# One merged change to a two-block transformer kernel: shared expert in the router, another summation of the last stage's rows, another form of its router, halved normalisation items and unused products at the attention starts

**Trace summary.** How to read it: one execution, slowest core, us unless ns; L and a number is a source line. 1 busy time by engine, 2 the same in 40 slices (tenths; PEclk the granted TensorE clock), 3 DMA queues, 4 the chain that set the end, 5 groups by cost and what they waited for, 6 DMA issues and landing times. The chain is left out here.

```text
span 2098.9 us, 32585 instructions
## 1 busy us (share of the span) xinstructions
PE 1811.1 (86%) x12025; PEld 650.5 (31%) x12025; DVE 1473.1 (70%) x3104; ACT 1105.9 (53%) x1381; POOL 635.4 (30%) x771
## 2 busy tenths in 40 slices
PE   6446799999999999999499968888888888886989
PEld 3113233333333333333233312111211211113556
DVE  5876666667666666663344589999999999973633
ACT  4302245454444444445224238888887888884432
POOL 0032454544544454432025003303302500000152
PEclk9767799999999999999799969999999999998799
DMA  4000000000000000000021101211211121103114
GB/s 129 0 1 1 1 14 29 23 22 22 22 22 22 22 22 32 23 27 27 20 108 66 46 1 63 96 43 42 93 62 52 72 69 46 42 23 105 61 34 137
DMA packets 62331, 91.58 MB, mean 44 GB/s; under 512 B 21636, under 2 KB 38276, under 8 KB 62044
## 3 DMA queue, kind: packets, MB, share of 16 engines
q1 hardware_dynamic: 60604, 85.81, 12.0%
q0 software_dynamic: 1280, 2.62, 0.4%
q10 hardware_dynamic: 288, 1.05, 0.1%
HBM read 46.10 MB, written 38.51 MB: 40 GB/s over the span
## 5 line engine op out<-in xcount | busy, mean ns | idle before, releaser
L1634 DVE TENSOR_REDUCE h_m_half<-h_ps_max 128x1 f32<-128x512 f32 x1024 | 637.0, 683 | 35.1 <-PE h_ps_max L1343 31.5
L1519 ACT ACTIVATE h_P<-h_ps_st 128x1024 f32<-128x1024 f32 x512 | 497.8, 1023 | 86.6 <-PE h_ps_st L1359 84.0
L986 ACT ACTIVATE l_P<-l_ps_st 128x1024 f32<-128x1024 f32 (+3 forms) x384 | 306.9, 809 | 289.9 <-PE l_ps_st L841 288.8
L841 PE MATMUL l_ps_st<-l_Q,l_K 64*128 64x512 f32 (+3 forms) x1536 | 328.9, 508 | 2.2 <-DMA l_Q<-l_m_row 2.2
L1075 DVE CUSTOM_DVE_ANT_0 l_masked<-l_ps_t,l_mask 128x384 bf16<-128x384 f32 (+3 forms) x512 | 230.3, 487 | 78.6 <-PE l_ps_t L799 77.1
L1343 PE MATMUL h_ps_max<-h_K,h_Q 48*128 48x512 bf16 x1024 | 204.0, 395 | 80.4 <-DVE h_m_half L1634 77.8
L1369 PE MATMUL h_ps_o<-h_P,h_V 128*9 128x512 f32 x2048 | 268.6, 596 | 0.7 <-ACT h_P L1519 0.5
L1078 DVE TENSOR_REDUCE l_m_half<-l_ps_t 128x1 f32<-128x512 f32 x256 | 164.9, 686 | 97.1 <-PE l_ps_t L799 97.0
L1035 POOL TENSOR_SCALAR_AFFINE_SELECT l_P<-l_P 128x256 f32<-128x256 f32 x256 | 103.3, 408 | 379.1 <-ACT l_P L986 378.6
L1359 PE MATMUL h_ps_st<-h_Q,h_K 51*128 51x512 bf16 x1024 | 168.1, 380 | 15.4 <-ACT h_P L1519 11.2
L1343 PEld LDWEIGHTS h_ps_max<-h_K,h_Q 48*128 48x128 bf16 x1024 | 49.3, 93 | 404.7 <-DVE h_m_half L1634 387.7
(11 more groups left out here) (395 smaller groups left out, 2210.7 us busy)
## 6 DMA issues: line engine op xcount, KB each, us to landing
sums<-l_o SPq DMA_DIRECT2D x15, 512.0 KB
sums<-h_o SPq DMA_DIRECT2D x15, 512.0 KB, 2.6
h_K<-k_parts SPq DMA_DIRECT2D x32, 192.0 KB
h_Q<-q_parts SPq DMA_DIRECT2D x32, 192.0 KB
y_rows<-zero SPq DMA_DIRECT2D x8, 512.0 KB, 4.9
h_b<-h_a SPq DMA_DIRECT2D x32, 128.0 KB, 2.0
c_W<-in_W SPq DMA_DIRECT2D x16, 256.0 KB, 5.6
c_back<-y_rows SPq DMA_DIRECT2D x16, 256.0 KB, 5.3
```

What stands on the lines that cost most here:

```text
L841: last = pe.matmul(ps_st[x % 2][:, a, 0:w], K[n // NG % 2][rows, kt * 128:(kt + 1) * 128], Q[n % NQ][rows, c, p, q0 - c * CH:q0 - c * CH + ...
L986: act.activation(P[e % PR][:, :, 0:w], ps_st[slot["s", n, i, p] % 2][:, :, 0:w], ACT.Exp, scale=0.125).then_inc(consumed, 1)
L1519: act.activation(P[e % PR][:, :, :], ps_st[x % 2][:, :, :], ACT.Exp, scale=1.0 / 12.0).then_inc(consumed, 1)
L1634: dve.tensor_reduce(m_half[:, half, 2 * p + a, qt:qt + 1], ps_max[:, t % NB, :], AX.X, ALU.max, negate=True)\
```

**Old kernel.**

| what | us |
|---|---|
| median of 3 runs (lowest, highest) | 2093.67 (2092.78, 2094.29) |
| the profiled execution's own time | 2100.58 |
| its span | 2098.9 |
| TensorE busy (matmuls) | 1811.1, 86% of the span |
| VectorE (DVE) busy | 1473.1, 70% |
| ScalarE (ACT) busy | 1105.9, 53% |
| GpSimd (POOL) busy | 635.4, 30% |

**Computes.**

```python
h = _layernorm(x) * (1 + ca) + sa
x = x + ga * _L0_attn_ref(h, ...)          # recurrent mixer
h = _layernorm(x) * (1 + cb) + sb
x = x + gb * _L0_ffn_ref(h, ...)           # latent attention, then gated experts
...
x = x + ga * _L1_attn_ref(h, ...)          # 16 heads of 8 channels
h = _layernorm(x) * (1 + cb) + sb
x = x + gb * _L1_ffn_ref(h, ...)           # capacity experts

# in _L0_ffn_ref
xn = _rmsnorm(x, w_ln2)
shared = _experts(xn, sWg, sWu, sWd)       # silu(x Wg) * (x Wu), then Wd; inner width 64
logits = xn @ Wgate + expert_bias          # softmax, top 2, normalised to comb
routed = einsum('ne,nec->nc', comb, _experts(xn, Wg, Wu, Wd))

# in _L1_ffn_ref
logits = xf @ Wr                           # softmax, top 2, normalised to scores
# each expert takes its first 320 tokens; a token over that gets gelu(xf fw1 + fb1) fw2 + fb2
h = gelu(xf[idx] @ W1[e] + b1[e]); y = y.at[idx].add((h @ W2[e] + b2[e]) * w_e)
```

**Change tried.**

- `rmsnorm`: two of the four squares go from ScalarE to VectorE, and TensorE takes the batches in the order 0, 2, 1, 3.
- Latent attention: 18 products that nobody reads (`idle_products`, 128 columns, into the accumulator `ps_o`) stand ahead of the fourth item of its start, and two behind each item up to the first scores.
- Head attention: each item of the normalisation of batches 2 and 3 is split in two halves that stand behind successive maxima; unused products stand behind the other maxima, twelve of them ahead of the first turn, and two behind each of the next eight maxima. The bias product goes to `ps_o`, which is cleared afterwards.
- Shared expert: its products, activation and gating go to the router, two chunks side by side on 64 columns each. The gated experts keep four steps per chunk and one more down-product with 64 rows behind the fourth.
- Last router: eight products of 512 tokens with 32 columns of weights (eight used), evicted by ScalarE and transposed in eight pieces.
- Last sum: the two rows of a token are added by GpSimd and VectorE in turn, and TensorE transposes the sum; a partition now reads four neighbouring rows.

```diff
 
         @block.scalar
         def _(act):
-            for b in range(B):
+            for b in range(2):
                 act.activation(sq[:, batch(b)], src[:, batch(b)], ACT.Square).then_inc(squared, 1)
             act.wait_ge(meansq, B)
             act.activation(rows[:, :], ps[:, 0:128], ACT.Sqrt, bias=S.eps[:, 0:1]).then_inc(root, 1)
 
         @block.tensor
         def _(pe):
-            for b in range(B):
-                pe.wait_ge(squared, b + 1)
+            for b in (0, 2, 1, 3):
+                if b < 2:
+                    pe.wait_ge(squared, b + 1)
+                else:
...
                 mean_rows(pe, S, ps, sq, b).then_inc(meansq, 1)
             pe.wait_ge(inverted, 1)
...
@@ -308,6 +311,8 @@
 
         @block.vector
         def _(dve):
+            for b in range(2, B):
+                dve.tensor_tensor(sq[:, batch(b)], src[:, batch(b)], src[:, batch(b)], ALU.mult).then_inc(squared_dve, 1)
             dve.wait_ge(root, 1)
...
@@ -912,11 +917,18 @@
             pe.wait_ge(scaled, B)
             pe.wait_ge(cleared, 2)
             pe.wait_ge(ones_set, B)
+            def idle_products(count):
+                for _ in range(count):
+                    pe.matmul(ps_o[:, 0:128], S.ident[:, :], W.cos[:, 0:128], start=True, stop=True)
+
+            idle_products(18)
             for u in range(3, TURN_FROM):
                 emit(u)
+                idle_products(2)
             turn(0)
             for u in range(TURN_FROM, SCORES_FROM):
                 emit(u)
+                idle_products(2)
...
     NORM = [(x, b) for x in ("center", "rows", "spread") for b in (2, 3)]
-    NORM_AT = {4 * (k // 2) + k % 2: x for k, x in enumerate(NORM)}
+    NORM_AT = {2 * k: x for k, x in enumerate(NORM)}
...
-            def normalise(kind, b):
+            def normalise(kind, b, half):
                 to = free_slot(item[kind, b])[:, :, :].rearrange("p a c -> p (a c)")
+                pieces = range(2 * half, 2 * half + 2)
                 if kind == "center":
-                    last = center_batch(pe, S, to, b)
+                    last = center_batch(pe, S, to, b, (half,))
                 elif kind == "rows":
                     pe.wait_ge(squared, b - 1)
-                    last = batch_rows(pe, S, to, sq[b % 2])
+                    last = batch_rows(pe, S, to, sq[b % 2], pieces)
                 else:
                     pe.wait_ge(row_inverted, b - 1)
-                    last = batch_spread(pe, S, to, rows[b % 2])
-                last.then_inc(st_ready, 1)
+                    last = batch_spread(pe, S, to, rows[b % 2], pieces)
+                if half:
+                    last.then_inc(st_ready, 1)
+
+            def idle_products(count):
+                for _ in range(count):
+                    pe.matmul(ps_o[:, 0:128], S.ident[:, :], W.cos[:, 0:128], start=True, stop=True)
 
...
             pe.wait_ge(W.loaded, 16 * W.count)
-            pe.matmul(ps_max[:, 0, 0:1], Wo[:, 0, :], bv[:, 0:1], start=True, stop=True).then_inc(bias_made, 1)
-            pe.wait_ge(cleared, 1 + 2)
+            pe.matmul(ps_o[:, 0:1], Wo[:, 0, :], bv[:, 0:1], start=True, stop=True).then_inc(bias_made, 1)
             for u in range(HALF):
                 maxima(0, u)
+                if u == 0:
+                    pe.wait_ge(cleared, 1)
                 if u in NORM_AT:
-                    normalise(*NORM_AT[u])
+                    normalise(*NORM_AT[u], 0)
+                elif u - 1 in NORM_AT:
+                    normalise(*NORM_AT[u - 1], 1)
+                else:
+                    idle_products(2)
+            idle_products(12)
             turn(0)
             for u in range(HALF, HALF + LEAD):
                 maxima(0, u)
+                idle_products(2)
...
-            dve.memset(ps_o[:, :], 0.0).then_inc(cleared, 1)
             dve.wait_ge(W.loaded, 16 * W.count)
             dve.wait_ge(bias_made, 1)
-            dve.tensor_tensor(bo[:, 0:1], ps_max[:, 0, 0:1], S.vec("Wo_b"), ALU.add).then_inc(cleared, 1)
-            dve.wait_ge(cleared, 2)
-            dve.tensor_scalar(bo[:, :], S.mod[:, 1, 2, :], bo[:, 0:1], None, ALU.mult).then_inc(cleared, 1)
+            dve.tensor_tensor(bo[:, 0:1], ps_o[:, 0:1], S.vec("Wo_b"), ALU.add).then_inc(bias_read, 1)
+            dve.wait_ge(bias_read, 1)
+            dve.memset(ps_o[:, :], 0.0).then_inc(cleared, 1)
+            dve.tensor_scalar(bo[:, :], S.mod[:, 1, 2, :], bo[:, 0:1], None, ALU.mult).then_inc(bias_read, 1)
...
-                    if n == 0 and u - 2 in NORM_AT:
-                        normalise(*NORM_AT[u - 2])
+                    if n == 0 and u - 3 in NORM_AT:
+                        normalise(*NORM_AT[u - 3])
...
-    W.count = 3
+    W.count = 5
...
+    sp.dma_start(S.gated.sWg[:, :], A["sWg"][0]).then_inc(W.loaded, 16)
+    sp.dma_start(S.gated.sWu[:, :], A["sWu"][0]).then_inc(W.loaded, 16)
...
+        sh_act, sh_up = [[sb(f"{x}{i}", [128, CH]) for i in range(2)] for x in ("sh_act", "sh_up")]
+        sh_made, sh_moved, sh_multiplied = sem("sh_made"), sem("sh_moved"), sem("sh_multiplied")
...
         @block.gpsimd
         def _(pool):
-            pool.memset(S.gated.Wg[:, X // 2, 64:128], 0.0).then_inc(S.gated.padded, 1)
-            pool.memset(S.gated.Wu[:, X // 2, 64:128], 0.0).then_inc(S.gated.padded, 1)
-            pool.wait_ge(S.gated.padded, 2)
-            pool.memset(S.gated.Wd[64:128, X // 2, :], 0.0).then_inc(S.gated.padded, 1)
+            for k in range(NS2):
+                pool.wait_ge(sh_moved, 2 * k + 2)
+                pool.tensor_tensor(GW.shared[:, k, :], sh_act[k % 2][:, :], sh_up[k % 2][:, :], ALU.mult).then_inc(sh_multiplied, 1)
+            pool.wait_ge(GW.loaded, 16 * GW.count)
+            pool.tensor_copy(GW.pick_b[:, :, :], GW.pick[:, :, :])
 
         @block.tensor
         def _(pe):
@@ -1716,6 +1748,14 @@
                     pe.wait_ge(kept_across, k // 4 + 1)
                 last = pe.transpose(ps[:, k, :], across[:, k * 128:(k + 1) * 128], S.ident[:, :])
             last.then_inc(made, 1)
+            for k in range(NS2):
+                for i, w in enumerate((GW.sWg, GW.sWu)):
+                    if k >= 2:
+                        pe.wait_ge(sh_moved, 2 * (k - 2) + i + 1)
+                    for a in range(2):
+                        last = pe.matmul((ps_s, ps_x)[k % 2][64 * a:64 * a + 64, i, :], w[:, :], src[:, (2 * k + a) * CH:(2 * k + a + 1) * CH],
+                                         start=True, stop=True)
+                    last.then_inc(sh_made, 1)
             pe.wait_ge(weighed, 1)
             for q in range(B):
                 if q >= 2:
...
                 act.activation(across[:, c * CH:(c + 1) * CH], ps_x[:, c, :], ACT.Identity).then_inc(kept_across, 1)
+            def move_shared(k):
+                if k >= 2:
+                    act.wait_ge(sh_multiplied, k - 1)
+                for i, (to, f) in enumerate(((sh_act, ACT.Silu), (sh_up, ACT.Identity))):
+                    act.wait_ge(sh_made, 2 * k + i + 1)
+                    act.activation(to[k % 2][:, :], (ps_s, ps_x)[k % 2][:, i, :], f).then_inc(sh_moved, 1)
+
+            move_shared(0)
+            move_shared(1)
             act.wait_ge(diff, 1)
             act.activation(e2[:, :], e2[:, :], ACT.Exp).then_inc(exped, 1)
...
-    for c in range(2):
+def center_batch(pe, S, ps, b, halves=range(2)):
+
+    for c in halves:
         last = pe.matmul(ps[:, c * CH:(c + 1) * CH], S.center[:, :], S.xT[:, batch(b, c)], start=True, stop=True)
...
-    for k in range(4):
+def batch_rows(pe, S, ps, sq, pieces=range(4)):
+
+    for k in pieces:
         for c in range(2):
...
-def batch_spread(pe, S, ps, rows):
-
-    for k in range(4):
+def batch_spread(pe, S, ps, rows, pieces=range(4)):
+
...
 
-    NP = X // 2 + 1
...
 
     W = S.gated = State()
     W.Wg, W.Wu, W.Wd = sb("Wg", [D, NP, 128]), sb("Wu", [D, NP, 128]), sb("Wd", [128, NP, D])
-    W.pick = sb("pick", [3 * X, NP - 1, 128])
-    W.loaded, W.padded = semaphore(nc, ctx, "g_loaded"), semaphore(nc, ctx, "g_padded")
+    W.sWg, W.sWu, W.sWd = sb("sWg", [D, 64]), sb("sWu", [D, 64]), sb("sWd", [128, D])
+    W.shared = sb("shared", [128, N // CH // 2, CH])
+    W.pick, W.pick_b = sb("pick", [3 * X, NP, 128]), sb("pick_b", [3 * X, NP, 128], BF16)
+    W.loaded = semaphore(nc, ctx, "g_loaded")
...
 
-    W, NP = S.gated, X // 2 + 1
+    W = S.gated
     for to, x in ((W.Wg, "Wg"), (W.Wu, "Wu")):
-        sp.dma_start(to[:, 0:NP - 1, :].rearrange("p n (a i) -> p (n a) i", a=2), A[x].rearrange("e d i -> d e i")).then_inc(W.loaded, 16)
-    sp.dma_start(W.Wd[:, 0:NP - 1, :], A["Wd"].rearrange("(n a) i d -> (a i) n d", a=2)).then_inc(W.loaded, 16)
-    for to, x in ((W.Wg[:, NP - 1, 0:64], "sWg"), (W.Wu[:, NP - 1, 0:64], "sWu"), (W.Wd[0:64, NP - 1, :], "sWd")):
-        sp.dma_start(to, A[x][0]).then_inc(W.loaded, 16)
+        sp.dma_start(to[:, :, :].rearrange("p n (a i) -> p (n a) i", a=2), A[x].rearrange("e d i -> d e i")).then_inc(W.loaded, 16)
```

(103 more changed lines are left out.)

12 lines of the change are left out of this document (4 added, 8 removed).

**Outcome.** Faster: a run takes 1.3% less time than it did.

| kernel | median us (lowest, highest) | ratio to before, 95% interval | profiled span us | mean granted clock |
|---|---|---|---|---|
| before | 2093.98 (2092.78, 2094.58) | 1 | 2098.9 | 0.943 |
| after | 2066.24 (2064.51, 2067.39) | 0.9871 [0.9859, 0.9884] | 2065.7 | 0.957 |

The change makes the kernel 27.7 us faster by the medians; by the ratio it is 27.0 us (0.0129 of 2093.5 us), with an interval of 24 to 30 us. The times are those of undisturbed executions; one of 2209.9 us, at a granted clock of 0.823 with the old sum put back, is left out. The two spans differ by 33.2 us. The 5.5 us too many lie in the profile of before, which holds a stall that a second profile of the same kernel doesn't have (experiment 12). It cuts both kernels at the same events.

What follows compares the result with a forecast made beforehand. The prediction took six places, each bound differently (TensorE throughout the gated experts, landing loads at the end), with gains adding: 13 + 1 + 7.5 + 5.5 + 2 + 4 = 33 us, cut to 31, giving 2062 us, range 2050 to 2075.

Steps and rivals of the forecast that it cites:

- new waits: Whole kernel: some of the 33 us summed gain should be lost to new waits, so 31 us.
- Shared expert: Gated experts and router: two up-products fewer in eight chunks save 17 us, 4 us charged in the router, 13 us net.
- Squares on two engines: Normalisation (`rmsnorm`): squares shared by two engines save 1 us more.
- Last router: Last router: 14.01 us of narrow products become 3.64 us plus about 3 us of eviction and transposes, 7.5 us gained.
- End: Last sum: 14.52 us of TensorE summation shrinks, the landing of loads takes over as the limit, 5.5 us gained.
- Latent beginning: Start of latent attention: unused products should raise the clock sooner, though the 18 outlast their gap; 2 us credited.
- Head beginning: Start of head attention: unused products should raise the clock sooner and halved items keep VectorE fed; 4 us credited.
- The way to a slower kernel: Attention beginnings: about 86 unused products never raise the clock, adding 38 us against 27 gained, about 2105 us; chance 0.02 slower.

Runs made afterwards that it cites:

- experiment 12: The kernel before, unchanged, profiled once more: 2094.92 us, profiled span 2093.2 us.

**Why the prediction was right, and which of its terms were not.**

The prediction gave 2062 us, 31 us faster; measured were 2066.2 us and 27 us. The main cause stands: TensorE has less to do in the two stages where it sets the pace. The shared expert's up-products left the gated experts, whose stretch fell from 144.0 to 132.2 us (TensorE was busy for 139.9 of the 144.0), and the last router's 14.0 us of narrow products became 3.5 us and a few transposes, its stretch falling from 73.1 to 64.0 us. Put back alone, the first cost 9.8 us and the second 8.2 us. The unused products at the attention beginnings (6.7 us when taken away) and the new last sum with its loads (2.3 us) make up the rest; the four add up to 27.0 us, each known to 3 or 4 us. The terms themselves were less good than their sum: the shared expert, the end, the heads and the squares were priced too high, the latent beginning and the last router a little too low, and 2 us were taken off for new waits that were not named. That the total came within 5 us is in part luck.

- **Shared expert: predicted 17 us in the experts less 4 in the router, 13 net. Measured: 11.8 in the experts, 0.7 behind the router, less 2.8 in it, 9.7 net.** Two sizes were off. The two up-products were priced at 1.1 us each, the length of a row; in a full sequence the next product starts 0.86 us after the one before, so the rows overlap and the pair was worth 1.7 us. And the remaining down-product, now with 64 rows of weights, cost about 0.4 us more per chunk than one with 128: padding it with zeros to 128 rows took 2.95 us off the experts. By these two figures the eight chunks would have gained 10.6 us; put back alone they lost 10.9, and the rest of the 11.8 is not explained. The loss in the router, charged to an overhang of TensorE and ScalarE, has another cause: VectorE's operations with GpSimd's multiplications, and a cast, beside them took 0.71 to 1.45 us in place of 0.29 to 0.43. With the multiplications moved behind VectorE's chain the router's stretch fell from 18.4 to 15.4 us. TensorE's shared products, priced at 14.6 us at half clock, ran at full clock, a pair every 0.86 us and 7.1 us in all, wholly within its wait. So there was no overhang of TensorE, and that the 4 us charged for it come near the 2.8 us lost is luck.
- **Squares on two engines: predicted 1 us.** Not seen: the stretch took 25.8 and 27.3 us in two profiles of the kernel before and 25.9 to 27.6 us with the change. From the first square to the square root it was 5.9 us before and 6.1 with the change: TensorE's sums of the squares, 4.8 and 4.9 us long, start right behind the first square and set the pace, at half clock for much of the time.
- **Last router: predicted 7.5 us.** Right: 8.2 us when undone, 9.2 us by the traces. The 3 us charged for eviction and transposes were ample; the transposes take 1.5.
- **End: predicted 5.5 us, since landing would take over from TensorE's 14.5 us of sums.** The landing did take over, but the end is only 1.5 us shorter (2.3 us when the old sum was put back). This is the term most wrong in proportion. 4.2 MB of rows arrive until 14.9 us after the first is issued, and behind the last of them stand an addition, a join, eight transposes at half clock and the last join, 4.2 us from the last landing (2057.8) to the last join's end (2062.0). The transfers' price should have been worked out, not only named. At the 293 GB/s that the prediction read from the kernel before, 4.2 MB take over 14 us, as long as the sums; with the old sum and the old layout put back the last rows landed 17.5 us after the first load was issued. That they now land 2.6 us earlier goes with the layout of the loads (pieces of 2 KB at 380 GB/s, before 512 bytes at 291), which the prediction didn't price; no run parts it from the sum. Reading only one row of two took 3.3 us off the end and no more, as VectorE's joins are next.
- **Latent beginning: predicted 2 us.** The clock was full for good from 201.7 us on, where in two profiles of the kernel before it was from 239.9 and from 258.6 us on, and the attention 4.2 us shorter than in one of these profiles and 2.3 us shorter than in the other. The prediction said that the 18 products outlast their gap, and they do: moved ahead of the wait they took 4.3 us in place of 7.0, and the attention shortened by 3.6 us more.
- **Head beginning: predicted 4 us.** Measured 2.7. Counted from the first maxima, the clock was full for good after 31.7 us, without the unused products after 48.9 and in the kernel before after 50.7, so the products do raise it sooner. But without them 1.9 of the 2.7 us are still there, perhaps from the halved items; six profiles with the same head code differ by 3 us, so the shares are not shown. Twelve products ahead of the first turn run mostly at half clock and take, with two more, 5.0 us; with six in their place, the heads were 1.6 us faster.
- **The way to a slower kernel, unused products that never raise the clock, did not come.** The granted clock was 0.92 and 1.00 at 200 to 220 us where it had been 0.50. Without the products it was 0.50 again, and the kernel slower.

**What to carry to other kernels.**

Price a product that you take out of a full sequence at the distance between two starts, and price what takes over as the limit before you book the gain: bytes over the rate that the same loads showed. Work moved into another engine's wait is free only if it doesn't slow the engine that is waited for: here the multiplications on GpSimd stretched VectorE's chain, and the same work on VectorE itself, after the chain, was cheaper. Unused products pay where they follow at once on real ones, ahead of a wait; with that, with the multiplications on VectorE and with the shared weights padded to 128 rows, the kernel took 2055.8 us (0.9824 [0.9811, 0.9838] of before), the fastest of this study.

**What the runs showed of the hardware that had not been expected.**

- **VectorE's operations with two inputs from SBUF are held up by GpSimd's multiplications, its reductions are not.** With a multiplication of GpSimd from 1032.73 to 1034.00, a reduction started at 1032.89 took its 0.42 us, and the comparison started at 1033.35 took 0.94 us, to 1034.29: it ended 0.29 us behind the multiplication. A cast to bf16 of one input took 1.24 us in place of 0.29. The Trainium skill (SBUF — State Buffer, "Who interferes with whom") says that VectorE with two SBUF inputs contends with a GpSimd instruction that reads SBUF, that the pair of ports which the two share is an exclusive lock, and that reductions never contend; these rows agree with all three, as far as GpSimd's spans, which are rough, can tell.
- **The clock falls in a gap and is slow to return.** The same 18 unused products took 6.95 us after 2.92 us of idling, the clock at half (1.2 GHz) from 194.9 to 201.7 us and so for most of them, and 4.29 us at full clock (2.4 GHz) when they followed at once on other work. The Trainium skill (TensorE: Matmul & The Clock Gate, "Why this matters for your kernels") advises against long idle gaps between bursts of matmuls; these runs agree, and show that products without a reader can be the filling.
- **A product with 64 rows of weights costs its neighbours, too.** It added 0.39 us to a sequence of products with 128 rows: 0.2 us at its own place, and 0.1 us each at the steps ahead of it and behind it.
- **The same rows came more slowly in small pieces.** In windows of 8 us, the first stores among them, 291 GB/s were moved where the 4.2 MB of loads are in pieces of 512 bytes, and 380 GB/s where they are in pieces of 2 KB, the 16 DMA engines busy throughout in both (shares of 1.17 and 1.03). The last of the 16 issues came 11.7 us behind the first in place of 7.8.
- **Where nothing was edited, stretches still differ by 1 to 3 us from run to run,** at the start (192.2 to 195.5 us), around the normalisations (25.8 to 27.6 us) and in the heads (713.3 to 716.3 us), where the clock changes level. A gain of that size is to be read in its own stretch, not in the total.
